# A convolution and Haar-wavelet kernel: the residual kept in memory, a deeper step order with second buffers, and stores issued by ScalarE

## The chip, the cores and the metric

The kernel runs on one core of a Trainium2 chip. The metric is the device time of one execution in microseconds (us), lower is better. The engines of the core are PE (TensorE, matmuls), DVE (VectorE), ACT (ScalarE), POOL (GpSimd) and SP (SyncE, which here only issues DMAs); each runs its own instructions in program order and waits on semaphores for the others.

## What is computed

The input is 4 images of 64 channels with 256 x 256 points, f32. Two layers follow each other; cut to what matters:

```
# layer 0: a separable long convolution per channel, and a scaled copy of x
k = outer(hx, hy)                      # hx, hy: small sine nets of 64 units, times a decay
x1 = irfft2(rfft2(x) * rfft2(k))[:256, :256] + x * bias
# layer 1: a 2D Haar transform, two branches, soft threshold, inverse transform, residual
f1 = haar2d(x1)
acc = 0
for i in range(2):
    f4 = einsum('bchw,oc->bohw', f1 * v[i], conv_w[i])
    acc += sign(f4) * relu(abs(f4) - tau[i])
out = haar2d(acc, inverse=True) + x1
```

The last line adds `x1`, the convolution's result, to the inverse transform. This is the residual of the title.

## The kernel before

The convolution is separable, so it is done by two triangular Toeplitz matmuls per channel, and the Haar transforms are matmuls with small sign tables. The work of a batch (one image, 4 in all) comes in three kinds of pieces:

- **Forward units**, 64 per batch, each two channels of one half of the rows (h = 0, then h = 1). `conv_rows` (L258, L259; one matmul per product for h = 0, two for h = 1), ACT copies the result out of PSUM (`take_rows`, L365), `conv_cols` (L268, L270), DVE adds `bias * img` (`take_conv`, L451), `haar_rows` (L279), ACT copies the result into the big coefficient array `coef` (`take_coef`, L371). Each unit needs three DMAs issued by SP: `toep_x`, `toep_y` and `img`.
- **Items**, 64 per batch, each 4 rows of coefficients with all channels. `haar_cols` (L294, L295), ACT copies to `spec` (`take_spec`, L377), `mix_channels` (L307, 8 matmuls on 64 rows), DVE multiplies by `v` (`scale`, L462), ACT takes sign and absolute value (L382, L383), POOL subtracts the threshold (`diff`, L528), DVE clips and applies the sign (`soft`, L468), POOL adds the two branches into `both` (`add_branches`, L535). Then PE transposes `spec` (`turn_spec`, L316, 4 matmuls with a unit matrix `eye`), and DVE adds the transposed spectrum, which is the residual in coefficient form, to `both` and writes the sum to `coef` (`gather`, L476).
- **Inverse units**, 64 per batch. ACT and POOL split the coefficients in a high and a low part (`turn_high` L392, `turn_low` L541), `inv_cols` (L325, 8 matmuls), again a high and a low part of the result (`cols_to_high` L398 on ACT, `cols_to_low` L482 on DVE), `inv_rows` (L334), DVE copies the result out of PSUM (`take_done`, L489), SP issues the store (`store`, L209).

All engines walk through the same list of steps; `schedule()` gives each piece a step, and each engine's loop gives the order within a step. With end = 64 + 71 b for batch b, forward units stand at steps end-63 to end, items at end-28 to end+2, end+4, end+5 and end+6 to end+36, inverse units at end+10 to end+73. So most steps hold one piece of each kind, belonging to two neighbouring batches. Between two batches `couple` (L496 to L499), three small DVE operations, joins the coarsest coefficients of the two halves (`coarse_ready`) and later splits them again (`split_ready`).

PSUM has 8 banks: `B_SPEC` is shared by `haar_cols` and `inv_rows`, `B_TURN` is for the transposes, and `inv_cols` has one bank (`B_COLS`) and one `cols` buffer. The order of PE in a step:

```python
for step in range(STEPS):
    if step + 1 in item_at:  haar_cols(...)
    if step + 1 in fwd_at:   conv_rows(...)
    if step - 1 in inv_at:   inv_rows(...)
    if step + 1 in item_at:  mix_channels(...)
    if step in fwd_at:       conv_cols(...)
    if step in inv_at:       inv_cols(...)
    if step - 1 in fwd_at:   haar_rows(...)
    if step - 2 in item_at:  turn_spec(...)
```

## Time and profile before

| | |
|---|---|
| median of 3 runs | 2212.51 us (2210.28 to 2214.13) |
| the profiled execution | 2210.48 us |
| its span in the trace | 2208.7 us |
| PE busy | 91% of the span |
| DVE, ACT, POOL busy | 62%, 55%, 53% |
| mean granted TensorE clock | 0.985 of full |
| DMA | 288 MB in SP's queue, 132 GB/s over the span |

The span is the time from the first to the last instruction that the profiler saw on the core; 1.8 us of the profiled execution lie outside it. A share of busy time is a mean over parts of the program that have different limits, so the stages are read one by one. In the tables below PE is the matmuls, PEld the weight loads beside them; "DMA share" is the mean busy share of the 16 DMA engines.

### The profile page before, as it was taken

To read this page: it belongs to the slowest core of one execution; us is meant where nothing else is said; L and a number is where in the kernel's file an instruction comes from. 1 tells how busy PE (TensorE), PEld (TensorE's weight loads), DVE (VectorE), ACT (ScalarE), POOL (GpSimd) and SP (SyncE) were. 2 spreads that over 40 slices of the span, in tenths; PEclk is the share of its full clock that TensorE was granted. 3 is DMA by queue.
4 is the path that set the end of the run, shared out by engine and by line. 5 is a ranking of instruction groups with operands and counts; after the bars stand their busy time and mean duration, and the time that the engine had idled before them with its cause. 6 is when DMAs were issued, how large, how long until landed. Compare 5 with 4: busy or idle time off the path is not lost.

```text
span 2208.7 us, 43821 instructions
## 1 busy us (share of the span) xinstructions
PE 2020.5 (91%) x16912; PEld 1847.9 (84%) x16912; DVE 1370.6 (62%) x1842; ACT 1207.9 (55%) x1796; POOL 1167.3 (53%) x772
## 2 busy tenths in 40 slices
PE   5999997999999998999999998899999999677655
PEld 4889997899899997899899998899999998566544
DVE  2225556766746666776756667766656666788744
ACT  1335555666555555666645555666645555556433
POOL 0004445666545555666635555666635555677633
PEclk9999999999999999999999999999999999999889
DMA  5775552444565553344475554244465554011122
GB/s 162 189 201 166 157 156 53 119 126 127 157 185 167 164 164 91 92 133 125 137 200 160 164 164 125 75 125 131 128 194 167 165 164 116 20 44 44 52 77 86
DMA packets 214939, 291.12 MB, mean 132 GB/s; under 512 B 16721, under 2 KB 148305, under 8 KB 214737
## 3 DMA queue, kind: packets, MB, share of 16 engines
q1 hardware_dynamic: 214736, 288.33, 45.8%
q8 instruction: 139, 2.28, 0.4%
q14 instruction: 64, 0.52, 0.1%
HBM read 220.89 MB, written 67.37 MB: 131 GB/s over the span
## 4 chain that ended last, share of the span: by engine, by line
PE 77%; DVE 9%; POOL 5%; issue 4%; DMA 3%; ACT 2%; DVEq 0%; SPq 0%; POOLq 0%; ACTq 0%
PE ps L268 11%; PE ps L307 11%; PE ps L325 10%; PE ps L259 9%; PE ps L279 9%; PE ps L334 6%; PE ps L258 5%; PE ps L270 5%; PE ps L294 5%; PE ps L295 4%; PE ps L316 4%; DVE mixed L468 3%; POOL both L535 3%; DMA img<-in_x 3%; DVE cols L482 2%
## 5 line engine op out<-in xcount | busy, mean ns | idle before, releaser
L541 POOL TENSOR_TENSOR turned<-coef,turned 128x512 fp32r<-128x512 f32 x256 | 366.2, 1430 | 630.4 <-ACT turned L392 630.4
L528 POOL TENSOR_TENSOR mixed<-mixed,t_sb 128x1024 f32<-128x1024 f32 x256 | 487.8, 1906 | 256.5 <-ACT mixed L383 256.5
L451 DVE SCALAR_TENSOR_TENSOR conv<-img,bias_sb,ps 128x256 f32<-128x256 f32 x512 | 223.2, 478 | 522.1 <-PE ps L270 522.1
L371 ACT COPY coef<-ps 128x512 f32<-128x512 f32 x256 | 155.6, 608 | 558.1 <-PE ps L279 558.1
L535 POOL TENSOR_TENSOR both<-mixed 128x512 f32<-128x512 f32 x256 | 326.3, 1275 | 145.1 <-DVE mixed L468 145.1
L462 DVE TENSOR_TENSOR mixed<-ps,v_sb 128x1024 f32<-128x1024 f32 x256 | 312.2, 1220 | 64.8 <-POOL both L535 49.4
L259 PE MATMUL ps<-toep_x,img 128*128 128x128 f32 x2048 | 337.1, 277 | 16.2 <-DMA img<-in_x 8.4
L468 DVE SCALAR_TENSOR_TENSOR mixed<-mixed,signs 128x1024 f32<-128x1024 f32 x256 | 347.2, 1356 | 0.0
L307 PEld LDWEIGHTS ps<-mix,spec 64*128 64x128 f32 x4096 | 253.6, 190 | 109.6 <-issue 91.7
L307 PE MATMUL ps<-mix,spec 64*128 64x128 f32 x4096 | 303.0, 288 | 29.3 <-DVE mixed L462 18.5
L268 PE MATMUL ps<-toep_y,rows 128*128 128x256 f32 x1024 | 327.5, 402 | 0.2 <-DVE conv L451 0.2
L325 PE MATMUL ps<-inv,turned 128*128 128x256 f32 x2048 | 312.1, 296 | 0.0
L259 PEld LDWEIGHTS ps<-toep_x,img 128*128 128x128 f32 x2048 | 281.4, 193 | 20.8 <-DMA img<-in_x 12.9
L334 PE MATMUL ps<-cols,inv_blk 128*128 128x512 f32 x512 | 185.5, 444 | 110.7 <-DVE cols L482 109.3
L325 PEld LDWEIGHTS ps<-inv,turned 128*128 128x128 f32 x2048 | 271.5, 195 | 7.9 <-issue 0.4
L382 ACT ACTIVATE signs<-mixed 128x1024 bf16<-128x1024 f32 x256 | 272.6, 1065 | 5.7 <-DVE mixed L462 5.4
L279 PE MATMUL ps<-rows_fwd,conv 128*128 128x128 f32 x2048 | 270.4, 275 | 0.0
L383 ACT ACTIVATE mixed<-mixed 128x1024 f32<-128x1024 f32 x256 | 269.3, 1052 | 0.0
L279 PEld LDWEIGHTS ps<-rows_fwd,conv 128*128 128x128 f32 x2048 | 250.6, 192 | 0.1
L489 DVE COPY done<-ps 128x512 f32<-128x512 f32 x256 | 176.0, 688 | 107.8 <-PE ps L334 107.7
L377 ACT COPY spec<-ps 128x512 f32<-128x512 f32 x256 | 150.6, 588 | 149.1 <-PE ps L295 149.1
L365 ACT COPY rows<-ps 128x512 f32<-128x512 f32 x256 | 150.8, 589 | 137.1 <-PE ps L259 137.1
(37 smaller groups left out, 2711.4 us busy)
## 6 DMA issues: line engine op xcount, KB each, us to landing
toep_y<-taps_dram SPq DMA_DIRECT2D x256, 256.0 KB, 4.1
img<-in_x SPq DMA_DIRECT2D x128, 512.0 KB, 4.9
out<-done SPq DMA_DIRECT2D x256, 256.0 KB, 4.2
img<-in_x SPq DMA_DIRECT2D x128, 256.0 KB, 3.8
toep_x<-taps_dram SPq DMA_DIRECT2D x128, 256.0 KB, 3.5
toep_x<-taps_dram SPq DMA_DIRECT2D x128, 128.0 KB, 3.1
v_sb<-in_v_tab SPq DMA_DIRECT2D x1, 512.0 KB, 5.3
t_sb<-in_tau_tab SPq DMA_DIRECT2D x1, 512.0 KB, 6.1
```

Of the source, the lines that this page charges most:

```text
L259: last = mm(o, img[:, u % 3, h, c, w], near[:, c, :], start=h == 0, stop=True, skip_group_check=True)
L268: mm(ps[:, B_CONV, o:o + SIDE], rows[:, u % 2, c, 0, :], toep_y[:, u % 2, c, ::-1], start=True, stop=False, skip_group_check=True)
L279: last = mm(ps[:, B_COEF, (c * NBLK + m) * P:(c * NBLK + m + 1) * P], conv[:, u % 2, c, m * P:(m + 1) * P], rows_fwd[:, :], start=True, st ...
L307: last = mm(v[:, gp, :, g, qb, :], spec[r, k % 4, g, qb * P:(qb + 1) * P], mix[r, :], start=True, stop=True)
L325: last = mm(ps[:, B_COLS, c * SIDE:(c + 1) * SIDE], turned[:, v % 2, part, c, m, :], inv[:, m, :], start=(part, m) == (0, 0), stop=(part, ...
L334: last = mm(ps[:, B_SPEC, :], inv_blk[:, :], cols[:, part, :, :].rearrange("p c w -> p (c w)"), start=part == 0, stop=part == 1)
L382: nc.scalar.activation(signs[:, k % 3, :], mixed[:, k % 3, :], ACT.Sign)
L462: V.tensor_tensor(mixed[:, k % 3, :].rearrange("p (r c) -> p r c", c=CH), ps[:, B_MIX:B_MIX + 2, :].rearrange("p g (r c) -> p (g r) c", c=CH),
L468: V.scalar_tensor_tensor(mixed[:, k % 3, :], mixed[:, k % 3, :], 0.0, signs[:, k % 3, :], ALU.max, ALU.mult).then_inc(soft_ready, 1)
L528: G.tensor_tensor(v, v, t_sb[:, h * ITEMS + q, :].unsqueeze(2).to_broadcast([P, 16, CH]), ALU.subtract).then_inc(diff_ready, 1)
L535: G.tensor_tensor(both[:, :].rearrange("p (m g c) -> p g m c", m=4, g=2), v[:, 0], v[:, 1], ALU.add).then_inc(both_ready, 1)
L541: G.tensor_tensor(turned[:, v % 2, 1, :, :, :].rearrange("p c b (g r) -> p c (b g) r", r=2), coef[:, h, :, :, 2 * cp:2 * cp + 2, :].rearra ...
```

## The change

The residual no longer goes through the coefficients. After `take_conv` SP stores the convolution's result to a memory tensor `conv_dram` (`keep_conv`), and 4 steps ahead of the inverse unit it loads it back into the result buffer `done` (`load_resid`), a ring of 7; `take_done` then adds PSUM to that buffer in place of copying. `turn_spec`, `gather`, `eye` and `both` go, and `add_branches` writes to `coef` itself. The freed PSUM bank goes to `inv_rows`; `cols` gets a second buffer, and in the last batch the banks of the finished forward pass serve as second banks for the spectra, for `inv_cols` and for `inv_rows`. The pieces move: `haar_cols` and `scale` one step earlier against the rest, `inv_rows` and `take_done` one step later, a batch takes 69 steps in place of 71 (inverse units at end+8 to end+71, the first items at end-27 to end+3). The stores of finished units are issued by ACT.

```diff
-STEPS = 64 + 71 * BATCH + 8
+STEPS = 64 + 69 * BATCH + 8
+RING = 7
+B_SPEC, B_ROWS, B_CONV, B_COEF, B_MIX, B_COLS, B_DONE = 0, 1, 2, 3, 4, 6, 7
+def spec_bank(k):
+    return B_COEF if k >= N_ITEMS - ITEMS - 1 and k % 2 else B_SPEC
+def cols_bank(v):
+    return B_ROWS if v >= N_UNITS - 2 * UNITS and v % 2 else B_COLS
+def done_bank(v):
+    return B_CONV if v >= N_UNITS - 2 * UNITS and v % 2 else B_DONE
+def users(bank, n):
+    return n if n and bank(n - 1) == bank(n) else n - 1
...
-            inv_at[end + 10 + j] = b * 2 * UNITS + j
+            inv_at[end + 8 + j] = b * 2 * UNITS + j
-            item_at[end - 28 + j] = b * 2 * ITEMS + j
+            item_at[end - 27 + j] = b * 2 * ITEMS + j
...
-            def store(v):
-                after(sp, done_ready, v + 1)
-                sp.dma_start(out[v], done[:, v % 2, :, :]).then_inc(stored[v % 2], 16)
+            def keep_conv(u):
+                sp.wait_ge(conv_ready, u + 1)
+                sp.dma_start(conv_dram[u], conv[:, u % 2, :, :]).then_inc(kept[u % 2], 16)
+            def load_resid(v):
+                sp.wait_ge(kept[v % 2], 16 * (v // 2 + 1))
+                after(sp, stored[v % RING], 16 * (v // RING))
+                sp.dma_start(done[:, v % RING, :, :], conv_dram[v]).then_inc(resid_loaded[v % RING], 16)
...
-                if step - 1 in inv_at:
-                    store(inv_at[step - 1])
+                    keep_conv(fwd_at[step])
+                if step + 4 in inv_at:
+                    load_resid(inv_at[step + 4])
...
                 if step + 1 in item_at:
-                    haar_cols(item_at[step + 1], upto(inv_at, step - 2))
+                    mix_channels(item_at[step + 1])
+                if step + 2 in item_at:
+                    haar_cols(item_at[step + 2])
                 if step + 1 in fwd_at:
                     conv_rows(fwd_at[step + 1])
-                if step - 1 in inv_at:
-                    inv_rows(inv_at[step - 1], upto(item_at, step + 1))
-                if step + 1 in item_at:
-                    mix_channels(item_at[step + 1])
+                if step - 2 in inv_at:
+                    inv_rows(inv_at[step - 2])
...
-                if step - 2 in item_at:
-                    turn_spec(item_at[step - 2])
...
+            def store(v):
+                act.wait_ge(done_ready, v + 1)
+                nc.scalar.dma_start(out[v], done[:, v % RING, :, :]).then_inc(stored[v % RING], 16)
             for step in range(STEPS):
+                if step - 1 in inv_at:
+                    cols_to_high(inv_at[step - 1])
+                if step - 3 in inv_at:
+                    store(inv_at[step - 3])
                 if step - 2 in fwd_at:
                     take_coef(fwd_at[step - 2])
...
+                if u >= 2:
+                    dve.wait_ge(kept[u % 2], 16 * (u // 2))
                 for c in range(2):
                     last = V.scalar_tensor_tensor(conv[:, u % 2, c, :], img[:, u % 3, h, c, :], bias_sb[:, 2 * cp + c:2 * cp + c + 1],
...
             def take_done(v):
                 dve.wait_ge(done_psum, v + 1)
-                V.tensor_copy(done[:, v % 2, :, :].rearrange("p c w -> p (c w)"), ps[:, B_SPEC, :]).then_inc(done_ready, 1)
+                dve.wait_ge(resid_loaded[v % RING], 16 * (v // RING + 1))
+                result = done[:, v % RING, :, :].rearrange("p c w -> p (c w)")
+                V.tensor_tensor(result, ps[:, done_bank(v), :], result, ALU.add).then_inc(done_ready, 1)
...
-                G.tensor_tensor(both[:, :].rearrange("p (m g c) -> p g m c", m=4, g=2), v[:, 0], v[:, 1],
-                                ALU.add).then_inc(both_ready, 1)
+                G.tensor_tensor(coef[:, h, :, 2 * q:2 * q + 2, :, :].rearrange("p b g c r -> p r b (g c)"), v[:, 0], v[:, 1],
+                                ALU.add).then_inc(thresholded, 1)
```

PE in the middle of the program, in steps with one piece of each kind (forward unit of h = 0). Before, from one `inv_cols` to the next `mix_channels`:

```order
L325 MATMUL ps<-inv,turned 128x256 x8
L279 MATMUL ps<-rows_fwd,conv 128x128 x4
L316 MATMUL ps<-eye,spec 128x128 x4
L294 MATMUL ps<-fwd,coef 128x130
L295 MATMUL ps<-fwd,coef 128x130
L294 MATMUL ps<-fwd,coef 128x130
L295 MATMUL ps<-fwd,coef 128x130
L259 MATMUL ps<-toep_x,img 128x128 x4
L334 MATMUL ps<-cols,inv_blk 128x512 x2
L307 MATMUL ps<-mix,spec 128x2x64 x8
```

And of the change, at the same place (line numbers of the changed kernel):

```order
L335 MATMUL ps<-inv,turned 128x256 x8
L298 MATMUL ps<-rows_fwd,conv 128x128 x4
L325 MATMUL ps<-mix,spec 128x2x64 x8
L312 MATMUL ps<-fwd,coef 128x130
L313 MATMUL ps<-fwd,coef 128x130
L312 MATMUL ps<-fwd,coef 128x130
L313 MATMUL ps<-fwd,coef 128x130
L278 MATMUL ps<-toep_x,img 128x128 x4
L343 MATMUL ps<-cols,inv_blk 128x512 x2
L287 MATMUL ps<-toep_y,rows 128x256
```

The four transposes (L316) are gone, and the mixing matmuls stand ahead of the `haar_cols` of the next item, not behind those of their own.

DVE after the last forward unit, where only items and inverse units are left. Before:

```order
L462 TENSOR_TENSOR mixed<-ps,v_sb 128x1024
L476 TENSOR_TENSOR coef<-ps,both 128x2x2x128
L482 TENSOR_TENSOR cols<-ps,cols 128x512
L468 SCALAR_TENSOR_TENSOR mixed<-mixed,signs 128x1024
L489 COPY done<-ps 128x512
```

And of the change:

```order
L486 TENSOR_TENSOR cols<-ps,cols 128x512
L481 SCALAR_TENSOR_TENSOR mixed<-mixed,signs 128x1024
L474 TENSOR_TENSOR mixed<-ps,v_sb 128x2x8x64
L493 TENSOR_TENSOR done<-ps,done 128x512
L486 TENSOR_TENSOR cols<-ps,cols 128x512
```

`gather` (L476) is gone, the copy of the result (L489) has become a sum (L493), and `scale` (L474) stands behind `soft` (L481).

SP in the same steps as PE above; the names are the destination and source of each DMA. Before:

```order
L195 DMA toep_x<-taps_dram 128x2x128 [waits rows_psum]
L205 DMA toep_y<-taps_dram 128x2x256 [waits conv_psum]
L200 DMA img<-in_x 128x512 [waits conv_ready]
L209 DMA out<-done 128x512 [waits done_ready]
L195 DMA toep_x<-taps_dram 128x2x128 [waits rows_psum]
```

And of the change:

```order
L208 DMA toep_x<-taps_dram 128x2x128 [waits rows_psum]
L218 DMA toep_y<-taps_dram 128x2x256 [waits conv_psum]
L213 DMA img<-in_x 128x512 [waits conv_ready]
L222 DMA conv_dram<-conv 128x512 [waits conv_ready]
L227 DMA done<-conv_dram 128x512 [waits stored4,kept0]
L208 DMA toep_x<-taps_dram 128x2x128 [waits rows_psum]
```

The store of the result has left this queue; a store and a load of the same size stand in its place, and the load waits for the landing of a store that ACT issues.

## Rows read from the trace of the kernel before

**Rows 1.** The page's busy times (us, share of the span, instructions).

```profile
PE 2020.5 (91%) x16912; PEld 1847.9 (84%) x16912; DVE 1370.6 (62%) x1842; ACT 1207.9 (55%) x1796; POOL 1167.3 (53%) x772
```

**Rows 2.** Busy time by stretch; ahead of the comma start, end and length.

```profile
core 0: us, PE busy (x) PEld busy (x) DVE busy (x) ACT busy (x) POOL busy (x), PEclk, DMA share, GB/s
33.00:142.00 109.00, 100.35 (x740) 93.58 (x739) 27.04 (x62) 35.94 (x61) 0.00 (x0) 1.00 0.72 189
164.62:170.84 6.22, 6.22 (x58) 5.87 (x57) 2.01 (x4) 3.70 (x5) 1.94 (x2) 1.00 0.63 170
...
349.06:386.64 37.58, 26.93 (x238) 24.01 (x237) 26.11 (x26) 20.14 (x25) 21.28 (x14) 0.91 0.09 22
630.30:637.95 7.65, 7.65 (x68) 7.06 (x68) 3.39 (x5) 4.61 (x7) 3.19 (x3) 1.00 0.56 173
653.69:661.77 8.08, 8.08 (x72) 7.49 (x71) 5.13 (x8) 4.71 (x7) 4.63 (x4) 1.00 0.55 161
854.86:895.98 41.12, 31.39 (x268) 27.43 (x267) 29.65 (x32) 22.14 (x29) 23.16 (x15) 0.92 0.16 46
1002.55:1009.79 7.24, 7.24 (x64) 6.66 (x63) 5.05 (x8) 4.62 (x7) 4.57 (x4) 1.00 0.50 129
603.49:609.26 5.77, 5.66 (x44) 5.29 (x43) 2.25 (x4) 2.22 (x4) 1.29 (x1) 1.00 0.82 222
1364.01:1404.26 40.25, 30.54 (x268) 26.73 (x267) 29.65 (x32) 22.13 (x29) 23.20 (x15) 0.96 0.15 46
1872.23:1897.30 25.07, 18.02 (x163) 15.53 (x161) 20.03 (x24) 12.64 (x18) 13.96 (x9) 1.00 0.09 33
1897.30:2074.07 176.77, 131.75 (x1098) 112.67 (x1098) 142.04 (x142) 105.74 (x145) 130.74 (x88) 0.94 0.10 37
2074.07:2208.70 134.63, 74.09 (x394) 61.14 (x394) 61.23 (x86) 44.04 (x78) 55.95 (x42) 0.89 0.21 79
```

**Rows 3.** Waits: who waited for whom, us in total, times, longest.

```profile
PE ps L334 <- DVE cols L482: 109.3, 84, 2.8
```

**Rows 4.** Timeline between two batches: start, us, engine, line, operation.

```profile
1364.65 0.98 PEld L279 LDWEIGHTS ps<-rows_fwd,conv 128*128 128x128 f32 x8
...
1376.29 1.98 DVE L497 TENSOR_TENSOR coef<-coef 128x128 f32<-128x128 f32 x1
```

**Rows 5.** `soft` by its line, from 1430 and from 1897 us: ns min/median/max.

```profile
L468 DVE SCALAR_TENSOR_TENSOR mixed<-mixed,signs x23: 1215/1215/1218, 1434.8 to 1594.0; 128x1024 f32<-128x1024 f32 x23
...
L468 DVE SCALAR_TENSOR_TENSOR mixed<-mixed,signs x30: 1215/2091/2561, 1898.5 to 2070.4; 128x1024 f32<-128x1024 f32 x30
```

**Rows 6.** Timeline of a late step with an item and an inverse unit.

```profile
2060.77 1.28 POOL L535 TENSOR_TENSOR both<-mixed 128x512 f32<-128x512 f32 x1 [1.16 <-DVE mixed L468]
...
2062.01 1.91 POOL L528 TENSOR_TENSOR mixed<-mixed,t_sb 128x1024 f32<-128x1024 f32 x1
...
2062.16 1.23 DVE L462 TENSOR_TENSOR mixed<-ps,v_sb 128x1024 f32<-128x1024 f32 x1 [0.87 <-POOL both L535]
...
2064.05 1.06 ACT L382 ACTIVATE signs<-mixed 128x1024 bf16<-128x1024 f32 x1
...
2064.22 1.29 POOL L541 TENSOR_TENSOR turned<-coef,turned 128x512 fp32r<-128x512 f32 x1 [0.30 <-ACT turned L392]
```

**Rows 7.** Timeline of the last inverse units, at full and at half clock.

```profile
2104.09 2.04 PEld L325 LDWEIGHTS ps<-inv,turned 128*128 128x128 f32 x8
...
2150.89 0.59 ACT L398 CAST cols<-ps 128x512 fp32r<-128x512 f32 x1 [1.97 <-PE ps L325]
...
2151.37 0.64 ACT L392 CAST turned<-coef 128x512 fp32r<-128x512 f32 x1
...
2152.59 1.14 PEld L325 LDWEIGHTS ps<-inv,turned 128*128 128x128 f32 x8
```

**Rows 8.** DMA `img`, 40 to 130 us; then the last stores' issue (ns min/median/max).

```profile
DMA to landing us min/median/max: 3.1/3.5/3.8
...
L209 SPq DMA_DIRECT2D out<-done x28: 332/332/333, 2113.7 to 2196.9; - x28
```

More of the change, by code:

```diff
@@ L107, in conv_wavelet_kernel @@
         taps = spec[:, 0, :, :].rearrange("p a b -> p (a b)")
-        inv_in = both[:, :].rearrange("p (b w) -> p b w", b=NBLK)
+        inv_in = done[:, 1, :, :]
         blk_in = done[:, 0, 0, 0:P]
@@ L128, in conv_wavelet_kernel @@
         y_loaded = [sem(f"y_loaded{s}") for s in range(2)]
-        stored = [sem(f"stored{s}") for s in range(2)]
+        kept = [sem(f"kept{s}") for s in range(2)]
+        resid_loaded = [sem(f"resid_loaded{s}") for s in range(RING)]
+        stored = [sem(f"stored{s}") for s in range(RING)]
         rows_psum = sem("rows_psum")
@@ L163, in after @@
                 eng.wait_ge(s, n)
-        def upto(at, step):
-            return max((at[t] + 1 for t in range(step, step - 80, -1) if t in at), default=0)
         block = ctx.enter_context(nc.Block())
@@ L223, in _ @@
                         load_img(fwd_at[step] + 3)
-                if step - 1 in inv_at:
-                    store(inv_at[step - 1])
-            for s in range(2):
-                sp.wait_ge(stored[s], 16 * (N_UNITS // 2))
+                    keep_conv(fwd_at[step])
+                if step + 4 in inv_at:
+                    load_resid(inv_at[step + 4])
+            for s in range(RING):
+                sp.wait_ge(stored[s], 16 * len(range(s, N_UNITS, RING)))
         @block.tensor
@@ L281, in haar_rows, with haar_cols @@
                 last.then_inc(coef_psum, 1)
-            def haar_cols(k, inverted):
+            def haar_cols(k):
                 b, h, q = item_place(k)
@@ L306, in mix_channels @@
                             r = slice(gp * CH, (gp + 1) * CH)
[L307 removed]
+                            last = mm(v[:, gp, :, g, qb, :], spec[r, k % 2, g, qb * P:(qb + 1) * P], mix[r, :],
                                       start=True, stop=True)
                 last.then_inc(mix_psum, 1)
[L311 to L317 removed]
             def inv_cols(v):
                 pe.wait_ge(turned_ready, v + 1)
[L321 removed]
+                after(pe, cols_ready, users(cols_bank, v))
                 for c in range(2):
@@ L501, in _ @@
             for step in range(STEPS):
-                if step in item_at:
-                    scale(item_at[step])
-                if step - 3 in item_at:
-                    gather(item_at[step - 3])
+                for b in range(BATCH):
+                    if step == last_forward_step(b) + 7:
+                        couple(b, lambda: dve.wait_ge(thresholded, b * 2 * ITEMS + ITEMS + 1), split_step, split_ready)
                 if step - 1 in inv_at:
                     cols_to_low(inv_at[step - 1])
-                if step - 2 in item_at:
-                    soft(item_at[step - 2])
-                if step - 1 in inv_at:
-                    take_done(inv_at[step - 1])
-                if step in fwd_at:
-                    take_conv(fwd_at[step])
                 for b in range(BATCH):
@@ L516, in _ @@
                         couple(b, lambda: dve.wait_ge(coef_ready, (b + 1) * 2 * UNITS), coarse_step, coarse_ready)
-                    if step == last_forward_step(b) + 8:
-                        couple(b, lambda: dve.wait_ge(thresholded, b * 2 * ITEMS + ITEMS + 1), split_step, split_ready)
+                if step - 1 in item_at:
+                    soft(item_at[step - 1])
+                if step + 1 in item_at:
+                    scale(item_at[step + 1])
+                if step - 2 in inv_at:
+                    take_done(inv_at[step - 2])
+                if step in fwd_at:
+                    take_conv(fwd_at[step])
         @block.gpsimd
@@ L547, in _ @@
             for step in range(STEPS):
-                if step - 1 in item_at:
-                    diff(item_at[step - 1])
                 if step + 1 in inv_at:
                     turn_low(inv_at[step + 1])
-                if step - 2 in item_at:
-                    add_branches(item_at[step - 2])
+                if step in item_at:
+                    diff(item_at[step])
+                if step - 1 in item_at:
+                    add_branches(item_at[step - 1])
 def haar_order():
```

109 lines of the change are left out of this document (41 added, 68 removed).

## The prediction

> **What bounds the kernel now.** I read the page's busy times first: PE is busy for 91% of the span, no other engine for more than 62% [rows 1]. A mean says little here, so next came the busy times stretch by stretch, cut at the starts of `take_conv`, which happens once in each step that has a forward unit. In the middle of the program PE is busy for the whole step, and a step lasts as long as PE's work in it [rows 2]: 7.24 us with a forward unit of h = 0, an item and an inverse unit (called E), 8.08 with h = 1 (G), 5.77 with h = 1 and an inverse unit (F). These are three quarters of the time. PE is not busy throughout in two other places: between two batches (31 of 40 us, two further gaps of this kind lasting 41.12 and, in the first batch, 37.58), and behind the last forward unit, where 336 us pass in three stretches with PE busy for 72%, 75% and 55% [rows 2]. There PE waits most for DVE's low part of the columns, 109 us in 84 waits [rows 3]: one bank and one buffer for the columns, so the chain of an inverse unit hardly overlaps the next one's. At the very start (33 to 142 us) forward units run alone, with the DMA engines busy for 72%.
>
> **The transposes.** The trace has steps in which `turn_spec` had not yet begun: 7.65 us where later ones take 8.08 [rows 2]. So four transposes cost PE 0.43 us of a step. Steps that are all PE lose it: 25 of the first batch's 28 with h = 1, and in each later batch 26 E and 24 G. From the same rows come the prices of the pieces on PE: an inverse unit is 7.65 - 6.22 = 1.43, a forward unit of h = 1 is 5.77 - 1.43 = 4.34, an item without its transposes 6.22 - 4.34 = 1.88, a forward unit of h = 0 then 7.24 - 0.43 - 1.88 - 1.43 = 3.5.
>
> **The new step list.** From first to last forward unit a later batch now takes 468 us (from 1404.26 to 1872.23, [rows 2]). In the change this is one step without an inverse unit (5.4), 29 E of 6.81, one of h = 0 without an item (4.9), 4 F of 5.77 and 28 G of 7.65: 445 us. Three batches give -69, the first batch's 25 steps -11, together **-80**. For this nothing else may become longer than PE: in an E step ACT is busy for 4.62, DVE for 5.05, POOL for 4.57 us [rows 2], and all of them lose work or keep it, but for ACT's issue of a store (SP takes 0.33 us for one [rows 8]; I take 0.35 on ACT, bound 0 and twice that) and `take_done`, which becomes a sum of PSUM and SBUF like `cols_to_low` beside it. `add_branches` now writes in steps of two elements; no row of POOL shows that, so its 1.28 us [rows 6] are the lower bound and the 1.91 us of twice as many elements the upper. I take 1.28, as POOL's other odd layout (`turn_low`, which reads pairs) has 1.29. At 1.91 POOL would have 5.2 us of work and still be inside a step of 6.8.
>
> **Between two batches.** From the last `take_conv` to the next batch's first, 40 us pass over 8 steps; now there are 6. The chain that cannot be shortened, by rows: PE still has two inverse units, one item and two `haar_rows` (1.43 x 2 + 1.88 + 0.98 x 2 = 6.7 us, [rows 2, 4]) ahead of the last coefficients; a copy out of PSUM 0.6 (as in [rows 7]); the coupling, of whose two sums the second alone took 1.98 [rows 4], as long as a wait for POOL makes it, 2.0 in all; the coarse item's `haar_cols` and mixing 1.9; spectrum copy 0.6; `scale` 1.2: together 13. Two more turns of an item follow: sign and absolute value 2.1, `diff` 1.9, `add_branches` 1.3, `soft` 1.2, `scale` 1.2 [rows 5, 6], PE's item 1.9 and the unit's row and column matmuls 2.5: 25. With 2 for waits I take 27 us for two of the gaps and 26 for the first, which has no inverse units. Bounds: 22 (PE's work alone) and 40 (nothing gained). The sum is 80 for 119: **-39**.
>
> **Behind the last forward unit.** First item: by the same chain `scale` starts at 20 instead of 25 us, **-5**. Then 30 items with inverse units take 176.8 us, 5.89 each [rows 2], with PE busy for 75%. One would expect the second buffers to bring this down to POOL's own work, 1.29 + 1.91 + 1.28 = 4.5 us. But `soft`, 1.22 us in the middle of the program, takes 2.09 in the median here [rows 5], where POOL works nearly without a break: DVE and POOL hold each other up, as both read two operands from SBUF. POOL and `soft` one after the other make 5.7, and the kernel before is already at 5.9. So I take 5.75, **-4**.
>
> The Trainium skill says the same in "SBUF — State Buffer", section "Who interferes with whom": a DVE instruction with two SBUF inputs and a GpSimd instruction that reads SBUF exclude each other, and whichever started first keeps the port to its end. By that rule no reordering can pass 5.7; without it the sum would be 36 us lower.
>
> Last, inverse units alone: 134.6 us for 37 units and the run-out. With two banks and two buffers the loop goes over two units: columns done, ACT's high part 0.59, the store's issue 0.35, `turn_high` 0.64, POOL's low part 1.3, `inv_cols` about 1.2 [rows 6, 7], gaps 0.15: 4.2, or 2.1 a unit. PE needs 1.43 of it, and 2.9 if its granted clock falls from full (2.4 GHz) to half. Two units beside the last items at 5, 34 at 2.1 and 6.5 for the run-out with the last store make 88: **-47**. Bounds: those 1.43 and 2.9.
>
> **What is added: 64 MB stored, 64 MB loaded.** In the last stretch only stores run: 0.21 of 134.6 us for 79 GB/s, or 40 stores, so 256 KB cost the 16 engines 0.70 us [rows 2]. An E step has 3.6 us of DMA work and gets 5.0 of 6.8; G 4.4 and 5.8 of 7.65. Both fit, and their loads are issued more than a step ahead. Two places don't fit well. The first 30 steps have no cover: `img` is issued after a `take_conv` and wanted by the second step behind it, so two steps take a landing, 3.5 us [rows 8], and 3.4 for the row and column matmuls (2.5) and `take_conv` (0.9): 3.45 a step, as the rows have it (109 us for some 32 steps). With `keep_conv` in the same queue their share goes from 0.72 to 0.9; I take a landing of 4.3, +0.4 a step, **+12** (bounds 0, and 25 for a landing of 5.2). F has 4.7 + 1.4 = 6.1 us of DMA work in 5.77: **+6** over its 15 steps. The wait of `take_conv` for the store of two units ago has two steps' time and costs nothing while that lands within 5 us at the start or 12 later. `load_resid` waits on SP for the landing of a store that ACT issued near the start of the same step, with the next unit's loads queued behind it; it comes up only after `keep_conv`, some 6 us into the step.
>
> The Trainium skill ("DMA: Bandwidth & Descriptors", section "Bandwidth") puts the limit of HBM for one core at about 358 GB/s. F would need 1.83 MB in 5.77 us, 318 GB/s; by the page that fits and the 6 us go, by the trace's share of 0.82 at 222 GB/s it doesn't.
>
> **The sum.** -80 - 39 - 5 - 4 - 47 + 12 + 6 = -157. The profiled execution took 2210.5 us, so 2053.5; the median of the runs shown is 2 us above it: **2055 us**.
>
> **Rivals.**
> - *Memory gives out in part* (0.13). Shares near 0.9 at the start, above 1 in F, and landings that then stretch the G steps too: +40 to +115, 2095 to 2170 us. For it: F at 222 GB/s is the fastest stretch of the rows, with share 0.82 already. Against it: PE was busy for 5.66 of the 5.77 us even there [rows 2].
> - *Slower: a ceiling of the memory rate* (0.06). If no more than 200 GB/s can be had over a stretch, G and F, which move 1792 KB (`toep_x`, `toep_y`, `keep_conv`, `load_resid` and `store` of 256 KB each, `img` of 512), take 1.83 / 0.2 = 9.2 us, E 7.2, the start 4.6, the first batch's h = 1 steps 6.55: 84 x 1.5 + 15 x 3.4 + 87 x 0.4 + 32 x 1.1 + 28 x 0.3 = +256 instead of the +18, 2210 - 175 + 256 = 2291 us. By the same counts it decides near 208 GB/s. Against it: 222 in F.
> - *The inverse units alone stay at half clock* (0.10): PE is then the bound with 2.9 us a unit, +27: 2082 us. For it: at 2104 us the 8 weight loads took 2.04 us; against it: at 2152 us they were back at 1.14 with PE no busier [rows 7].
> - *The exclusion of `soft` and POOL is weaker than read, or the gaps close to 22 us* (0.08): 2005 to 2020 us.
> - *The transposes bring nothing* (0.05): their 0.43 us turn into a wait for ACT, which now also issues stores; -75 is lost, 2130 us.
>
> The forecast, with its own spread of 2020 to 2090, has 0.58. The range 2010 to 2130 leaves out the ceiling, the upper part of the first rival and a little at the bottom. A difference of 0.2% is about what a measurement of this kernel can tell from none. Faster: all but the ceiling and a sliver, 0.92; the same 0.02; slower 0.06.
>
> **What would show it.** E, G and F steps of 6.8, 7.65 and about 5.8 us with PE busy throughout; gaps between batches of 27 us; `soft` still above 2 us behind the last forward unit, at 5.75 us an item; inverse units alone at 2.1 us with full clock; `img` landings above 4 us in the first 100 us, PE waiting for them. I am wrong if E or G steps show PE waiting for a DMA or for ACT, if `add_branches` is far above 1.3 us, or if SP stands at `load_resid` while loads behind it are due.

## The result and the profile after

The changed kernel takes 2017.4 us in the median of 4 runs (2016.5 to 2019.3), the kernel before 2211.4 beside it: a ratio of 0.912 (95% interval 0.911 to 0.914). The forecast was 2055, so the sign and the range held, and the kernel was 38 us faster than forecast; the forecast's own spread, 2020 to 2090, was missed by 3. One of the four runs of b1 below took 2663 us at a mean granted clock of 0.66 and is left out of b1's figures.

The page's busy times, as [rows 1]:

```profile
PE 1892.9 (94%) x15888; PEld 1753.5 (87%) x15888; DVE 1234.2 (61%) x1586; ACT 1200.6 (60%) x1796; POOL 1208.5 (60%) x772
```

PE lost 128 us of work, yet the span lost 191. The rest is idle time of PE, and the stretches that answer to [rows 2] show where: the start; E, G, the four F steps of the second batch, and those of the third with the two steps ahead of them; two of the three gaps between batches; the first item, the 30 items and the inverse units of the end.

```profile
33.00:142.00 109.00, 92.68 (x654) 84.83 (x654) 24.43 (x56) 31.80 (x54) 0.00 (x0) 0.98 0.81 230
910.02:916.76 6.74, 6.74 (x60) 6.31 (x59) 4.52 (x7) 4.60 (x7) 4.62 (x4) 1.00 0.70 213
1173.00:1180.64 7.64, 7.64 (x68) 7.21 (x67) 4.53 (x7) 4.70 (x7) 4.66 (x4) 1.00 0.85 247
574.29:598.26 23.97, 22.93 (x178) 21.95 (x177) 11.30 (x17) 10.60 (x19) 10.52 (x8) 1.00 0.98 341
1031.34:1066.12 34.78, 33.40 (x262) 31.63 (x261) 19.07 (x28) 17.96 (x29) 17.91 (x13) 1.00 0.90 290
350.54:379.26 28.72, 23.13 (x186) 20.60 (x185) 23.37 (x17) 17.08 (x22) 19.82 (x13) 0.76 0.20 56
817.85:846.78 28.93, 24.79 (x218) 22.25 (x217) 24.21 (x25) 19.48 (x26) 22.09 (x15) 0.94 0.29 97
1752.62:1775.00 22.38, 18.23 (x168) 15.91 (x166) 19.57 (x22) 15.15 (x20) 17.06 (x11) 0.98 0.42 142
1775.00:1933.82 158.82, 118.30 (x990) 106.06 (x990) 134.10 (x117) 104.79 (x148) 156.61 (x89) 0.92 0.26 84
1933.82:2017.40 83.58, 64.30 (x362) 48.16 (x362) 54.46 (x80) 42.76 (x73) 55.93 (x41) 0.93 0.71 227
```

E and G are PE's work and nothing else: PE is busy for the whole step, at a DMA share of 0.70 and 0.85. The gaps fell to 28 to 29 us, the end from 336 to 265. In the 30 items of the end POOL now has hardly a pause: it is busy for 156.6 of 158.8 us, where before it was for 130.7 of 176.8 [rows 2].

Where the time went, kernel by kernel (us; worked out in each trace from the starts of `take_conv`, `scale` and `take_done`; "batch" is from the first to the last `take_conv` of the second of the four, "gap" what follows it, "items" the 30 at the end, "inverse" the rest of the span, with the median time of a unit in it):

| kernel | span | first 36 steps | E | G | batch | gap | items (each) | inverse (unit) |
|---|---|---|---|---|---|---|---|---|
| before | 2208.7 | 137.8 | 7.23 | 8.08 | 468.2 | 41.1 | 176.8 (6.01) | 134.6 (3.08) |
| changed | 2017.4 | 151.2 | 6.74 | 7.63 | 438.6 | 28.9 | 158.8 (5.32) | 83.6 (1.91) |
| a1 | 2350.6 | 154.3 | 7.88 | 9.26 | 534.6 | 28.1 | 158.4 (5.32) | 131.6 (3.66) |
| a2 | 2002.4 | 140.3 | 6.74 | 7.63 | 437.1 | 28.9 | 158.7 (5.31) | 83.3 (1.90) |
| a3 | 2143.6 | 149.4 | 7.07 | 7.65 | 453.9 | 40.0 | 164.5 (5.55) | 125.3 (3.08) |
| a4 | 2041.2 | 150.9 | 6.74 | 7.63 | 438.6 | 28.9 | 158.7 (5.32) | 109.0 (2.68) |
| a5 | 2058.8 | 149.5 | 6.74 | 7.63 | 438.2 | 28.2 | 158.4 (5.32) | 130.9 (3.64) |
| b1 | 1985.8 | 148.6 | 6.74 | 7.63 | 438.8 | 28.3 | 132.0 (4.36) | 81.8 (1.91) |
| b2 | 2026.4 | 159.6 | 6.74 | 7.63 | 439.6 | 28.2 | 158.7 (5.31) | 84.0 (1.91) |
| b3 | 1991.5 | 129.5 | 6.74 | 7.63 | 437.0 | 28.9 | 158.7 (5.31) | 85.1 (1.91) |
| d1 | 2012.6 | 151.5 | 6.74 | 7.63 | 438.8 | 27.4 | 157.9 (5.32) | 83.0 (1.92) |

Between the changed kernel and before, with the other batches and gaps taken in the same way: three later batches -88 (438.6, 438.9, 438.6 for 468.2, 468.0, 468.0), the first batch +1, gaps -33 (28.7, 28.9, 28.3 for 37.6, 41.1, 40.2), the first item behind the last forward unit -3, the items -18, the inverse units alone -51: together the -191 of the spans.

### The profile page after: what moved, and what is told of

It reads as the page before. It is cut to its first block, busy times and chain, and to the rows that moved or that the text cites. A ratio compares the mean times of both kernels' runs of the same rounds, so it can differ in the third digit from the quotient of the medians.

```text
span 2017.4 us, 41770 instructions
## 1 busy us (share of the span) xinstructions
PE 1892.9 (94%) x15888; PEld 1753.5 (87%) x15888; DVE 1234.2 (61%) x1586; ACT 1200.6 (60%) x1796; POOL 1208.5 (60%) x772
## 4 chain that ended last, share of the span: by engine, by line
PE 79%; POOL 10%; DMA 5%; DVE 2%; ACT 2%; issue 1%; ACTq 0%; SPq 0%; DVEq 0%
PE ps L325 11%; PE ps L278 11%; PE ps L287 10%; PE ps L335 10%; PE ps L298 10%; PE ps L312 7%; PE ps L277 6%; PE ps L289 5%; PE ps L313 5%; DMA img<-in_x 5%; PE ps L343 4%; POOL turned L544 4%; POOL mixed L531 4%; POOL coef L538 2%; DVE conv L466 1%
## 5 line engine op out<-in xcount | busy, mean ns | idle before, releaser
L531 POOL TENSOR_TENSOR mixed<-mixed,t_sb 128x1024 f32<-128x1024 f32 x256 | 492.0, 1922 | 360.6 <-ACT mixed L390 360.6
L544 POOL TENSOR_TENSOR turned<-coef,turned 128x512 fp32r<-128x512 f32 x256 | 401.1, 1567 | 440.0 <-ACT turned L399 440.0
L481 DVE SCALAR_TENSOR_TENSOR mixed<-mixed,signs 128x1024 f32<-128x1024 f32 x256 | 368.1, 1438 | 34.9 <-POOL mixed L531 34.6
L405 ACT CAST cols<-ps 128x512 fp32r<-128x512 f32 x256 | 150.2, 587 | 398.8 <-PE ps L335 396.9
L538 POOL TENSOR_TENSOR coef<-mixed 128x512 f32<-128x512 f32 x256 | 329.3, 1286 | 1.3 <-DVE mixed L481 1.3
L493 DVE TENSOR_TENSOR done<-ps,done 128x512 f32<-128x512 f32 x256 | 176.1, 688 | 243.3 <-PE ps L343 243.2
L474 DVE TENSOR_TENSOR mixed<-ps,v_sb 128x1024 f32<-128x1024 f32 x256 | 311.7, 1218 | 8.5 <-PE ps L325 8.5
L278 PEld LDWEIGHTS ps<-toep_x,img 128*128 128x128 f32 x2048 | 283.3, 194 | 31.4 <-DMA img<-in_x 23.3
L287 PE MATMUL ps<-toep_y,rows 128*128 128x256 f32 x1024 | 306.7, 381 | 0.1
L486 DVE TENSOR_TENSOR cols<-ps,cols 128x512 fp32r<-128x512 f32 x256 | 176.8, 690 | 157.6 <-ACT cols L405 157.4
L312 PE MATMUL ps<-fwd,coef 128*128 128x130 f32 x1024 | 235.9, 313 | 7.0 <-DVE coef L503 7.0
```

Source lines behind the costliest of these rows:

```text
L278: last = mm(o, img[:, u % 3, h, c, w], near[:, c, :], start=h == 0, stop=True, skip_group_check=True)
L287: mm(ps[:, B_CONV, o:o + SIDE], rows[:, u % 2, c, 0, :], toep_y[:, u % 2, c, ::-1], start=True, stop=False, skip_group_check=True)
L312: mm(ps[:, spec_bank(k), o:o + EDGE], four[0], fwd[:, 0, 0:EDGE], start=True, stop=False, skip_group_check=True)
L474: V.tensor_tensor(mixed[:, k % 3, :].rearrange("p (m g c) -> p g m c", g=2, c=CH), ps[:, B_MIX:B_MIX + 2, :].rearrange("p g (m c) -> p g m ...
L481: V.scalar_tensor_tensor(mixed[:, k % 3, :], mixed[:, k % 3, :], 0.0, signs[:, k % 3, :], ALU.max, ALU.mult).then_inc(soft_ready, 1)
L531: G.tensor_tensor(v, v, t_sb[:, h * ITEMS + q, :].unsqueeze(2).to_broadcast([P, 16, CH]), ALU.subtract).then_inc(diff_ready, 1)
```

## The experiments

Diffs are against the changed kernel, but for a3.

**a3_old_order: the residual through memory alone.** `turn_spec`, `gather` and their buffers go, `keep_conv`, `load_resid` and the ring of seven `done` come; step list, single banks and SP's stores stay as before. Against the kernel before:

```diff
-            def turn_spec(k):
...
-            def gather(k):
...
+RING = 7
...
+                    keep_conv(fwd_at[step])
                 if step - 1 in inv_at:
                     store(inv_at[step - 1])
+                if step + 4 in inv_at:
+                    load_resid(inv_at[step + 4])
```

> The kernel before with the residual through memory alone: no transposes, no gather, the ring of 7, but 71 steps, the old order within a step, one bank and buffer each, stores by SP. Theory: about half of the gain is the transposes; E 6.8, G 7.65 and the first batch's h = 1 steps 6.22 as in the change, but gaps between batches still near 37 us and inverse units alone at 3.1 us: 2211 - 75 - 10 + 18 = 2144 us, between 2125 and 2155. Rival 1: the transposes are nearly the whole gain, 2020 to 2040 us. Rival 2: they bring little without the deeper order, as PE then waits elsewhere, above 2180 us.

Measured: 2148.2 us, ratio 0.971 (0.969 to 0.973). So of the 194 us the residual through memory brings 62 by itself, and the order with its second buffers and the stores on ACT 131 more (a5 below has the share of the stores). G is 7.65, as in the changed kernel, but E stays at 7.07: in the old order PE's weight loads wait up to 0.3 us a step for the low part of the columns, 17 times between 940 and 1060 us, or once a step:

```profile
PEld ps L338 <- DVE cols L475: 4.3, 17, 0.3
```

**a4_one_bank: the new order without the second banks.**

```diff
-    return B_COEF if k >= N_ITEMS - ITEMS - 1 and k % 2 else B_SPEC
+    return B_SPEC
...
-    return B_ROWS if v >= N_UNITS - 2 * UNITS and v % 2 else B_COLS
+    return B_COLS
...
-    return B_CONV if v >= N_UNITS - 2 * UNITS and v % 2 else B_DONE
+    return B_DONE
```

> The change without the second banks of the last batch (one bank each for spectra, inv_cols and inv_rows); the two column buffers in SBUF stay. Theory: with one bank inv_cols of a unit waits for the low part of the unit before, so inverse units alone take about 2.6 us (inv_cols 1.2, high part 0.59, low part 0.69, gaps) against 1.92, while items with inverse units stay at 5.3: 35 x 0.7, about 2041 us. Rival: the loop over ACT and POOL sets the pace whatever the banks, 2017 us. Second rival: spectra and items also wait for their one bank, 5.9 us an item as before the change: 2060 us.

Measured: 2050.4 us, ratio 0.927 (0.924 to 0.930); 33 us above the changed kernel's median; the profiled execution, the fastest of the four, is 24 us above in its span. All of these 24 are in the inverse units alone, 2.68 us each instead of 1.91: the next unit's columns wait for the low part of this one's, as in [rows 3], though for less.

```profile
PE ps L335 <- DVE cols L486: 33.5, 33, 1.0
```

The items stay at 5.32 with one bank each, so what shortened them from 6.01 is not the banks. In a3 they are at 5.55 with the old order: 0.46 of the 0.69 us came with the residual's removal, the rest with the order.

**a2_no_memory: the change without its traffic.**

```diff
-                    keep_conv(fwd_at[step])
-                if step + 4 in inv_at:
-                    load_resid(inv_at[step + 4])
...
-                V.tensor_tensor(result, ps[:, done_bank(v), :], result, ALU.add).then_inc(done_ready, 1)
+                V.tensor_copy(result, ps[:, done_bank(v), :]).then_inc(done_ready, 1)
```

> keep_conv and load_resid left out and take_done a copy out of PSUM, so the residual is left out of the output; order, banks and queues as in the change. Theory: the 128 MB cost only where PE waits for img already (the first 35 steps, about 0.4 us each) and a little in the F steps; E and G steps stay at 6.74 and 7.63: 1997 to 2002 us. Rival 1: the traffic is hidden everywhere, 2017 us. Rival 2: it also slows the steps that look bound by PE, which then fall below 6.7 and 7.6: 1985 us or less.

Measured: 2002.9 us, ratio 0.906 (0.903 to 0.908): the 128 MB cost 14.5 us, 11 of them in the first 36 steps (151.2 against 140.3) and 3.5 in the three later batches together. E, G, items and inverse units are the same to 0.01 us.

**b2_double_keep: a second store of every kept unit, 64 MB more.**

```diff
+                sp.dma_start(spare_dram[u], conv[:, u % 2, :, :]).then_inc(spare[u % 2], 16)
...
+                    dve.wait_ge(spare[u % 2], 16 * (u // 2))
```

> The change with every keep_conv done twice, to a second memory tensor that nobody reads: 64 MB more stores, and take_conv waits for both. Theory: the DMA engines are busy for 0.70 of an E step, 0.81 of a G step and 0.9 of an F step now, and 256 KB cost them 0.70 us, so E and G still fit and stay at 6.74 and 7.63 us; the first 35 steps, where PE waits for img, lose 0.4 us each and F 0.3 to 0.7: 2030 to 2045 us. Rival: memory is already at its edge, G steps go above 8 us and E above 7: 2080 us or more.

Measured: 2027.8 us, ratio 0.918 (0.916 to 0.920), 10 us for half as much again as the change added, 8 of them in the first 36 steps, which lost 0.23 us each where 0.4 were expected. There the landing of `img` grows with the traffic: 3.5 us before [rows 8], then in the changed kernel and in b2, from 40 to 130 us:

```profile
DMA to landing us min/median/max: 3.8/4.3/6.0
```

```profile
DMA to landing us min/median/max: 4.0/4.8/5.5
```

**b3_img4: a fourth `img` buffer,** loads one unit earlier, with a ring of five `done` to make room.

```diff
-RING = 7
+RING = 5
...
-        img = sb("img", [P, 3, NBLK, 2, SIDE])
+        img = sb("img", [P, 4, NBLK, 2, SIDE])
...
-                    if fwd_at[step] + 3 < N_UNITS:
-                        load_img(fwd_at[step] + 3)
+                    if fwd_at[step] + 4 < N_UNITS:
+                        load_img(fwd_at[step] + 4)
...
-                if step + 4 in inv_at:
-                    load_resid(inv_at[step + 4])
+                if step + 2 in inv_at:
+                    load_resid(inv_at[step + 2])
```

> The change with a fourth img buffer, so img is issued a step earlier; for the room the ring goes from 7 to 5, and load_resid stands 2 steps ahead of its unit instead of 4. Theory: the first 35 steps wait for img's landing, 3.9 us a step on average; with a step more to land they fall to what the DMA engines need, about 3.3 us: 2017 - 18, about 1998 us, the rest unchanged. Rival 1: those steps are bound by the DMA rate, not by when img is issued, 2012 to 2017 us. Rival 2: the shorter ring makes SP wait for stores again and E, G or the inverse units alone slow down, above 2030 us.

Measured: 1993.3 us, ratio 0.902 (0.900 to 0.904): 24 us faster than the changed kernel. The first 36 steps fall from 151 to 130. From 33 to 142 us, and in the four F steps of the second batch, in b3:

```profile
33.00:142.00 109.00, 105.52 (x786) 99.45 (x786) 28.75 (x66) 37.43 (x63) 0.00 (x0) 1.00 0.92 278
551.74:574.32 22.58, 22.58 (x178) 21.82 (x177) 11.21 (x18) 10.63 (x19) 10.49 (x8) 1.00 0.98 356
```

At the start PE is busy for 105.5 of 109 us where the changed kernel has 92.7, and the DMA engines move 278 GB/s for 230. So the start was bound by the landing of one transfer, and not by the rate of all. The same shows in F: with the same traffic and `img` loaded a unit earlier PE waits for nothing, in all three later batches (22.58 us each, at 356, 361 and 364 GB/s), where the changed kernel takes 23.97, 24.48 and 23.90.

**a1_store_sp: SP issues the stores, ahead of `load_resid`.**

```diff
                     keep_conv(fwd_at[step])
+                if step - 3 in inv_at:
+                    store(inv_at[step - 3])
                 if step + 4 in inv_at:
                     load_resid(inv_at[step + 4])
...
-                if step - 3 in inv_at:
-                    store(inv_at[step - 3])
                 if step - 2 in fwd_at:
```

> Stores issued by SP again, everything else as in the change. Theory: load_resid then stands directly behind the very store whose landing it waits for (that of 7 units earlier), so SP is blocked for a landing, 5 to 6 us in the middle of the program. The unit loads have more slack than that, so E and G steps stay at 6.74 and 7.63 us with PE busy throughout. Behind the last item SP's round of store, landing and load lasts about 3 us against 1.92 us a unit now: 35 units at +1.1, about 2055 us. Rival 1: the queue of the store makes no difference, 2017 us. Rival 2: the unit loads come late behind the blocked load and every E and G step loses 1 us or more, above 2180 us.

Measured: 2349.3 us, ratio 1.060 (1.056 to 1.064), slower than before: the second rival came about, and not the theory, by which E and G would have kept their times. With a ring of seven, `load_resid` of the unit four steps ahead wants the slot of the unit stored three steps behind, and that store is now the instruction in front of it. SP's timeline over one step of a1 (L231 the store, L227 `load_resid`, L208 the next unit's load), and behind it three rows of a1's waits (us in total, times, longest; L283 is the first row matmul of a unit with h = 1, L284 that of one with h = 0):

```profile
1006.18 0.43 SPq L222 DMA_DIRECT2D conv_dram<-conv  x1
1006.65 0.43 SPq L231 DMA_DIRECT2D out<-done  x1
1012.20 0.32 SPq L227 DMA_DIRECT2D done<-conv_dram  x1
1012.57 0.43 SPq L208 DMA_DIRECT2D toep_x<-taps_dram  x1
```

```profile
SPq L180 <- DMA out<-done: 1151.4, 228, 7.7
...
PEld ps L283 <- DMA img<-in_x: 157.4, 89, 4.6
...
PEld ps L284 <- DMA img<-in_x: 105.1, 78, 4.3
```

SP stands for 5.1 us between the store's issue and `load_resid`, in nearly every step, and the three loads of the next unit, queued behind it, reach PE late. Waits are not all of it: of the 96 us that the second batch grew by, 25 are PE's own busy time, which went from 437.5 to 462.7 us beside a mean granted clock of 0.97 for 1.00. In the changed kernel, where ACT issues the store early in the step, the same wait of SP comes to a fifth; 210 of the 233 us lie behind 1775 us, where no unit has anything left to load, and 1.9 us in the whole second batch:

```profile
SPq L180 <- DMA out<-done: 232.7, 67, 29.5
```

**a5_store_sp_later_load: SP issues the stores, behind a `load_resid` of one step later.**

```diff
-                if step + 4 in inv_at:
-                    load_resid(inv_at[step + 4])
+                if step + 3 in inv_at:
+                    load_resid(inv_at[step + 3])
+                if step - 3 in inv_at:
+                    store(inv_at[step - 3])
...
-                if step - 3 in inv_at:
-                    store(inv_at[step - 3])
                 if step - 2 in fwd_at:
```

> As a1 (stores by SP), but load_resid one step later and ahead of the step's store, so that it waits for the store that was issued a whole step before. Theory: what made a1 slow was not the queue but that SP stood for the landing of the store it had issued just before; a step of 6.7 us covers a landing of 5 to 6 us, so E and G steps return to 6.74 and 7.63 us and only the inverse units alone, at 1.92 us a unit shorter than a landing, slow to 2.5 to 3: 2035 to 2055 us. Rival: two queues are needed for the traffic itself, and E and G stay near 8 and 9 us: above 2300 us.

Measured: 2061.1 us, ratio 0.933 (0.930 to 0.935). E, G, batches and gaps are those of the changed kernel: in the middle it is the place of the wait in a queue that counts, and not which engine's queue the store goes into. The Trainium skill ("DMA: Bandwidth & Descriptors", section "Issuing engines are not separate DMA queues") says that transfers run on the same 16 engines whoever starts them, and that a second issuer saves only issuing time; for the middle the trace agrees. Where a unit takes 2 us it does not end there: the inverse units alone take 3.64 us, not the 2.5 to 3 expected, as each `load_resid` on SP now waits for the landing of the store issued just ahead of it, and `take_done` for that load. A piece of that in a5:

```profile
1992.68 0.32 SPq L227 DMA_DIRECT2D done<-conv_dram  x1
...
1993.05 0.43 SPq L231 DMA_DIRECT2D out<-done  x1
...
1997.45 0.69 DVE L493 TENSOR_TENSOR done<-ps,done 128x512 f32<-128x512 f32 x1 [4.12 <-DMA done<-conv_dram]
1998.05 0.32 SPq L227 DMA_DIRECT2D done<-conv_dram  x1
```

So the store's move to ScalarE is worth 44 us against the best order on one queue that was tried, and the inverse units alone account for it (130.9 against 83.6 us).

**b1_soft_psum: at the end `soft` reads one operand from PSUM.**

```diff
+                if k >= N_ITEMS - ITEMS + 1:
+                    half = mixed[:, k % 3, :].rearrange("p (a b) -> p a b", a=2)
+                    factor = ps[:, B_CONV, :].unsqueeze(1).to_broadcast([P, 2, 512])
+                    V.scalar_tensor_tensor(half, half, 0.0, factor, ALU.max, ALU.mult).then_inc(soft_ready, 1)
+                    return
```

> The change with one bank for inv_rows; in the last batch's items of h = 1 (30 of them, most behind the last forward unit) soft multiplies by a PSUM bank in place of the signs, so the sign is left out there and soft has one SBUF input. Theory: soft and POOL exclude each other because both read two SBUF operands; soft goes back to 1.2 us, POOL works through without a stop, and an item with inverse unit takes POOL's own 1.29 + 1.90 + 1.28 = 4.5 us in place of 5.32: 30 x 0.8 less, about 1995 us. Rival: the 5.3 us are the chain through POOL, DVE and ACT, and nothing changes, 2017 us.

Measured: 1987.8 us in the median, ratio 0.900 (0.897 to 0.902). The 30 items fall from 158.8 to 132.0 us, 4.36 each where the theory had 4.5. In the changed kernel, one item of the end (POOL `add_branches` L538, `turn_low` L544, `diff` L531; DVE `soft` L481):

```profile
1862.33 1.29 POOL L538 TENSOR_TENSOR coef<-mixed 128x512 f32<-128x512 f32 x1
1862.40 2.30 DVE L481 SCALAR_TENSOR_TENSOR mixed<-mixed,signs 128x1024 f32<-128x1024 f32 x1 [0.69 <-POOL mixed L531]
...
1863.58 2.24 POOL L544 TENSOR_TENSOR turned<-coef,turned 128x512 fp32r<-128x512 f32 x1
...
1865.78 1.90 POOL L531 TENSOR_TENSOR mixed<-mixed,t_sb 128x1024 f32<-128x1024 f32 x1
...
1867.64 1.29 POOL L538 TENSOR_TENSOR coef<-mixed 128x512 f32<-128x512 f32 x1
```

And in b1 (`soft` L484, `add_branches` L543, `turn_low` L549, `diff` L536):

```profile
1863.25 1.38 POOL L543 TENSOR_TENSOR coef<-mixed 128x512 f32<-128x512 f32 x1
1863.41 1.22 DVE L484 SCALAR_TENSOR_TENSOR mixed<-mixed,ps 128x1024 f32<-128x1024 f32 x1 [0.62 <-POOL mixed L536]
1864.50 1.38 POOL L549 TENSOR_TENSOR turned<-coef,turned 128x512 fp32r<-128x512 f32 x1
...
1865.75 2.00 POOL L536 TENSOR_TENSOR mixed<-mixed,t_sb 128x1024 f32<-128x1024 f32 x1
```

The second bank of `done` is given up for this, which by a4 costs the items nothing. With one operand out of SBUF `soft` runs beside POOL at its own 1.22 us, and `turn_low` takes 1.38 instead of 2.24. That shows the mutual hold-up as the cause of 27 us.

**d1_soft_psum_gaps: the same in the gaps between batches.**

```diff
+                if k % (2 * ITEMS) in (ITEMS - 2, ITEMS - 1, ITEMS):
...
+                    V.scalar_tensor_tensor(half, half, 0.0, factor, ALU.max, ALU.mult).then_inc(soft_ready, 1)
```

> The changed kernel with one thing altered in the gaps between two batches: the three `soft` of each batch that took 2.28 us there (the items 30, 31, 32 of its 64) take their second operand from PSUM (what the bank of the convolution holds) and not from `signs`, so the sign is left out for these items and the output isn't the reference's; the next batch's first `conv_cols` waits for the last of them. Theory: the gaps took 28.7 us for the 26.7 of the prediction because two `soft` of the chain, priced at 1.22, took 2.28 beside `add_branches`; then these three take 1.22 each, the gaps 26 to 27.5 us, and the whole kernel 4 to 8 us less, 2010 to 2013 us. Rival: the gap is set by PE's own work (24.8 of 28.9 us) and the order of its waits, and the 1.07 us of a `soft` lie beside it; then the gaps stay at 28.3 us or above and the time at 2016 to 2019.

Measured: 2014.1 us, ratio 0.911 (0.909 to 0.913), which by itself is no difference from the changed kernel. The gaps tell a little more: the first stays at 28.7 us, the two others fall from 28.9 and 28.3 to 27.4. One `soft` of the second gap, in the changed kernel and in d1:

```profile
842.46 2.28 DVE L481 SCALAR_TENSOR_TENSOR mixed<-mixed,signs 128x1024 f32<-128x1024 f32 x1 [1.01 <-POOL mixed L531]
```

```profile
841.84 1.22 DVE L486 SCALAR_TENSOR_TENSOR mixed<-mixed,ps 128x1024 f32<-128x1024 f32 x1 [1.00 <-POOL mixed L538]
```

Three `soft` of each gap became 1.07 us shorter. What that is worth, the third gap tells best, as its granted clock is 1.00 in both kernels: 28.3 against 27.4, 0.9 us. In the second gap the clock differs too, 0.94 in the changed kernel against 1.00 in d1, and a5, b1 and b2 take 28.2 to 28.3 us there at 1.00 with the slow `soft`; so about 0.7 of its 1.5 us come with the clock. The first gap has a mean clock of 0.76 in both and gains nothing. In the changed kernel the clock was 1.00 for the first 6.9 us of it, with PE busy for 5.1 of them, then it fell; from 360 to 370 us:

```profile
360.00:370.00 10.00, 8.65 (x52) 7.60 (x51) 7.32 (x6) 4.97 (x6) 5.67 (x4) 0.50 0.00 0
```

At this lower of the two levels, 1.2 GHz, PE is busy for 8.65 of these 10 us, and from one `soft` to the next it takes 4.8 us, in d1 as in the changed kernel. The five kernels whose first gap had a clock of 0.82 to 0.88 (a2, a5, b1, b2, b3) took 28.1 to 28.2 us for it. Both theories are partly right. Of the first gap's 2.7 us above the forecast some 0.5 go with the lower clock; the rest stays open.

## Why the prediction was right, and where it was wrong

The direction and each mechanism that carried the sum showed up; several sizes, and the reason of one small term, did not.

- **Transposes: as forecast.** G 7.63 for 7.65, E 6.74 for 6.81, PE busy throughout. `add_branches` takes 1.29 us in the new layout, the lower bound, and the store's issue on ACT 0.34 us, which costs nothing since it runs beside a copy that ACT is already at (the two rows at 1992.75 below).
- **A later batch: 445 forecast, 438.6 measured; mis-sized at its edges.** The prediction counted "one step without an inverse unit (5.4), 29 E of 6.81". By the starts of `take_conv` the first three steps take 4.45, 5.76 and 6.00 us, not 5.4 and two full E (-2.8), and the last step ahead of the change of h and that ahead of the gap 5.79 and 5.83, not two more E (-2.0): there one of the three kinds of work has not begun or has ended. E and G themselves give -2.3, h = 0 without an item -0.4, the four F steps +0.9 (23.97 for four of 5.77). Three batches make -19 of the 38 us.
- **Start: +12 forecast, +11 measured (a2),** with the landing at the 4.3 us that was assumed. The first batch as a whole was forecast at +1 and measured at +1.
- **F: +6 forecast, about +3 measured (0.9, 1.4 and 0.8 in the three batches); the reason was wrong.** (The working, 6.1 less 5.77 over 15 steps, gives 5, and the prediction's own step list has 12.) It took a share of 0.82 at 222 GB/s for nearly full. In the changed kernel F runs at a share of 0.98 and 341 GB/s, and where 1.4 us of 35 are lost (from 1031 us on), PE waits for two single landings:

```profile
PE ps L277 <- DMA img<-in_x: 1.4, 2, 1.0
```

b3 settles it: with `img` loaded earlier, the same traffic in F costs PE nothing. The Trainium skill's limit of about 358 GB/s ("DMA: Bandwidth & Descriptors", section "Bandwidth") was the better guide here: by it F fits. The measurement goes past it, though, and decides: with one store more, the F steps of b2 moved 368, 374 and 371 GB/s. The share of the engines said little of what they could still move: it went from 0.82 to 0.98 while the rate went from 222 to 341 GB/s.
- **Gaps: 80 forecast, 86 measured.** The sum speaks of two turns of an item behind the coupling but adds the pieces of one, with one `soft` at 1.2 us; three of them take 2.28. The hold-up that the prediction read from the end of the program is in the gaps too: without it, and at full clock, d1's later gaps take 27.4 us for the 27 forecast. Of what is left a part goes with the clock, 0.94 in the second gap and 0.76 in the first, where the sum had prices at full clock; the rest of the first gap's excess stays open.
- **Items at the end: 5.75 forecast, 5.32 measured; mis-sized, -14 us.** The prediction read POOL as working "nearly without a break" there; it was busy for 130.74 of 176.77 us [rows 2], so the old 5.9 was not this chain alone. And "POOL and `soft` one after the other make 5.7" added durations measured alone. By the timeline `soft` ends 1.08 us after `add_branches` does (1864.70 less 1863.62), and `turn_low` 1.12 after `soft`, not 1.22 and 1.29: by the recorded times some 0.15 us overlap at each hand-over, and the same in all 30 items (1.08 and 1.12 to 1.16). With `diff`'s 1.90 and `add_branches`' 1.29 that makes 5.39, less 0.08 that POOL's own instructions overlap: 5.31. The Trainium skill ("SBUF — State Buffer", section "Who interferes with whom") states that a DVE instruction with two SBUF inputs and a GpSimd instruction that reads SBUF exclude each other to the end of the first; b1 bears out the exclusion; the timeline shows its end some 0.15 us early, and the measured 5.31 decides. The price is 27 us for these 30 items instead of the 36 of the forecast.
- **Inverse units alone: 2.1 forecast, 1.91 measured, -4 us.** The loop over two units had 0.35 us for the store's issue. From 1990.85 us on, in the changed kernel:

```profile
1990.85 0.59 ACT L405 CAST cols<-ps 128x512 fp32r<-128x512 f32 x1 [0.77 <-PE ps L335]
1990.88 0.34 ACTq L409 DMA_DIRECT2D out<-done  x1
1991.33 0.66 ACT L399 CAST turned<-coef 128x512 fp32r<-128x512 f32 x1
...
1992.07 1.30 POOL L544 TENSOR_TENSOR turned<-coef,turned 128x512 fp32r<-128x512 f32 x1 [0.62 <-ACT turned L399]
...
1992.75 0.59 ACT L405 CAST cols<-ps 128x512 fp32r<-128x512 f32 x1 [0.76 <-PE ps L335]
1992.79 0.34 ACTq L409 DMA_DIRECT2D out<-done  x1
...
1993.42 1.01 PEld L335 LDWEIGHTS ps<-inv,turned 128*128 128x128 f32 x8 [0.67 <-POOL turned L544]
```

The issue lies beside ACT's copy, `turn_high` follows that copy at once, and without the 0.35 the loop of 4.2 is 3.85 for two units, 1.92 for one. The weight loads here are at the full clock's length (1.01 us for 8, where [rows 7] have 1.14 and 2.04), and the granted clock of the stretch is 0.93, with a piece at half and no more: the rival of the half clock throughout did not come about.

The sizes add up: -19 for the batches, -6 for F (what it cost is in the batches), +6 gaps, +2 first item, -14 items, -4 inverse units, -35 of the 38 us; the rest is between medians and profiled executions.

Of the other rivals, memory giving out and the ceiling fell with a2, b2 and b3: F, the step with the most traffic for its time, ran at 328 to 374 GB/s. "The exclusion is weaker than read, or the gaps close" gave 2005 to 2020 us, where the time came out; but only 14 of the 38 us are that, and the gaps went the other way, so that it landed there is in part chance. The wait of `load_resid` on SP, which the prediction put at nothing because SP comes to it 6 us into the step, is what a1 turns into +332 us, with the clock and some 48 us in the inverse units alone included. The cover held (1.9 us of waiting in the second batch), and the prediction named SP standing there among its signs of being wrong, but gave it no rival and no price.

## What to carry to other kernels

Before a queue is given an instruction that waits for a landing, look at what stands right behind it and how long ago the transfer it waits for was issued: the place of one store made 9% faster into 6% slower. Count the steps at the edges of a stage one by one with the work that each really holds, and where two engines exclude each other, look for the longer duration wherever they meet, not only where it was first seen: three `soft` of 1.07 us too much cost the third gap 0.9. A DMA share of 0.9, or of 0.98 as in b3's F, is not a bound while PE is still busy throughout; a landing time that stands in a two-step loop is one, and another buffer removes it.

## What the runs showed of the hardware that was not expected

- 356 to 364 GB/s of loads and stores together over the 22.6 us of b3's F steps, at a share of 0.98 to 1.02 with PE busy for all of it, and 368 to 374 in b2's. A packet's whole time is counted where it starts, so the share can pass 1.
- At the start the landing of 256 KB loads went up only from 3.5 to 4.6 us while the rate went from 189 to 278 GB/s (b3, its `img` loads from 40 to 110 us).
- By their recorded times two instructions that exclude each other by SBUF overlap by about 0.15 us at each hand-over, so a chain of four took 5.31 us where durations measured alone add up to 5.7. Held up, an instruction is recorded as long and not as waiting: `soft` at 2.30 us for 1.22, `turn_low` at 2.24 for 1.29.
- POOL writing every second element (`add_branches`, 1.29 us) is as fast as writing packed ones [rows 6].
- In the three gaps of one execution the mean granted clock was 0.76, 0.94 and 1.00, with PE busy for 23.1 of 28.7, 24.8 of 28.9 and 23.3 of 28.3 us; the second gap stood at 1.00 in three other kernels with the same work there (a5, b1, b2).
